# Plain fp32 matmuls in place of three-part split products for the input projections and the shared experts' up projections

### What is the reference?

```
h = layernorm(x) * (1 + ca) + sa
q, k, v = silu(h @ Wq.T), silu(h @ Wk.T), silu(h @ Wv.T)     # input projections
f, gate = log_sigmoid(h @ Wf.T), sigmoid(h @ Wg1.T @ Wg2.T)  # input projections
k = k / |k| per head
S[t] = exp(f[t]) * S[t-1] + k[t] v[t]^T;   o[t] = q[t] S[t]    # scan over the tokens
x = x + ga * (layernorm(o * gate) * ln_w) @ Wo.T
h = layernorm(x) * (1 + cb) + sb
shared = sum over 2 experts of (silu(h @ sw1.T) * (h @ sw3.T)) @ sw2.T   # shared up, shared down
routed = sum over the top 2 of 8 experts of weight * (silu(h @ w1.T) * (h @ w3.T)) @ w2.T
out = x + gb * (routed + shared)
```

### Which lines change?

`project` and `up` each issue one plain fp32 matmul where they issued `split3`; the weights are `watt` and a new buffer `w13` for the two shared experts, the moving operands `hT` and `h2T(b)`. All splits that only fed these are gone: `watt_hi`, `watt_lo`, `hT_hi`, `hT_lo`, `h2T_hi`, `h2T_lo`, and `w13_hi`, `w13_lo` for the shared experts (the eight routed ones are split as before, since the expert tiles still use them). `h2T` becomes two buffers, even and odd blocks, so `modulate_2(b)` now waits for the up projections of block b-2 and not for a split. `modulate_1(b)` now waits until the five projections of block b-1 have read `hT`. The order of the remaining calls is the same on each engine.

```diff
 # PE
-                    wait(pe, s_hT_hi, b + 1)
-                    wait(pe, s_hT_lo, b + 1)
+                    wait(pe, s_hT, b + 1)
...
-                split3(projected(b, n)[:, :], watt_hi[:, w, :], watt_lo[:, w, :], hT_hi[:, :], hT_lo[:, :]).then_inc(s_proj, 1)
+                pe.matmul(projected(b, n)[:, :], watt[:, w, :], hT[:, :], start=True, stop=True).then_inc(s_proj, 1)
...
-                    wait(pe, s_h2_hi, b + 1)
-                    wait(pe, s_h2_lo, b + 1)
+                    wait(pe, s_h2T, b + 1)
...
-                    ins = split3(pair_of(b, n)[j][:, :], w13_hi[:, e, w], w13_lo[:, e, w], h2T_hi[:, :], h2T_lo[:, :])
+                    ins = pe.matmul(pair_of(b, n)[j][:, :], w13[:, e, w], h2T(b), start=True, stop=True)
 # ACT
-                wait(act, s_hT_lo, b)
+                wait(act, s_proj, 5 * b)
                 act.activation(hT[:, :], abank[:, :], ACT.Identity, bias=shift1[:, b:b + 1], scale=scale1[:, b:b + 1]) \
                     .then_inc(s_hT, 1)
-                wait(act, s_hT, b + 1)
-                wait(act, s_proj, 5 * b)
-                act.activation(hT_hi[:, :], hT[:, :], ACT.Copy).then_inc(s_hT_hi, 1)
...
-                wait(act, s_h2_lo, b)
+                wait(act, s_f1, NF1 * (b - 1))
...
-            def split_h2(b):
-                wait(act, s_f1, NF1 * b)
-                wait(act, s_h2T, b + 1)
-                act.activation(h2T_hi[:, :], h2T[:, :], ACT.Copy).then_inc(s_h2_hi, 1)
 # POOL (and the calls of both in first_period, period and drain)
-            def split_h(b):
-                wait(pool, s_hT_hi, b + 1)
-                wait(pool, s_proj, 5 * b)
-                pool.tensor_tensor(hT_lo[:, :], hT[:, :], hT_hi[:, :].bitcast(F32), ALU.subtract).then_inc(s_hT_lo, 1)
-
-            def split_h2(b):
-                wait(pool, s_f1, NF1 * b)
-                wait(pool, s_h2_hi, b + 1)
-                pool.tensor_tensor(h2T_lo[:, :], h2T[:, :], h2T_hi[:, :].bitcast(F32), ALU.subtract).then_inc(s_h2_lo, 1)
 # DVE
-            dve.wait_ge(s_watt_hi, 1)
-            dve.tensor_tensor(watt_lo[:, :, :], watt[:, :, :], watt_hi[:, :, :].bitcast(F32), ALU.subtract) \
-                .then_inc(s_watt_lo, 1)
-            dve.wait_ge(s_hT_hi, 1)
-            dve.tensor_tensor(hT_lo[:, :], hT[:, :], hT_hi[:, :].bitcast(F32), ALU.subtract).then_inc(s_hT_lo, 1)
```

More of the change, by code:

```diff
@@ L152, in build @@
         watt = sb("watt", [P, 5, P])
-        watt_hi = sb("watt_hi", [P, 5, P], F32R)
-        watt_lo = sb("watt_lo", [P, 5, P], F32R)
         attw_sb = sb("attw_sb", [P, 4 * P + H + 1 + NEXP])
@@ L160, in build @@
         wo_c = sb("wo_c", [P, B, P])
-        w13_hi = sb("w13_hi", [P, NFF, NC * 2 * P], F32R)
-        w13_lo = sb("w13_lo", [P, NFF, NC * 2 * P], F32R)
+        w13 = sb("w13", [P, NSH, NC * 2 * P])
+        w13_hi = sb("w13_hi", [P, NEXP, NC * 2 * P], F32R)
+        w13_lo = sb("w13_lo", [P, NEXP, NC * 2 * P], F32R)
         w2_sb = sb("w2_sb", [P, NFF, NC, P])
@@ L178, in build @@
         hT = sb("hT", [P, TB])
-        hT_hi = sb("hT_hi", [P, TB], F32R)
-        hT_lo = sb("hT_lo", [P, TB], F32R)
         decay, gate, qT, vT = (sb(n, [P, 2, TB]) for n in ("decay", "gate", "qT", "vT"))
@@ L208, in build @@
         h2 = sb("h2", [P, 2, NT, ROW])
-        h2T_hi = sb("h2T_hi", [P, TB], F32R)
-        h2T_lo = sb("h2T_lo", [P, TB], F32R)
+        h2T_odd = sb("h2T_odd", [P, TB])
         hot = sb("hot", [P, 2, NT, NEXP], BF16)
@@ L219, in build @@
         work = sb("work", [P, NFF * TB])
-        w13 = work[:, 0:NSH * TB].rearrange("p (e n) -> p e n", n=TB)
         w13_in = work[:, (NFF - 2) * TB:].rearrange("p (e n) -> p e n", n=TB)
-        G, silu, shared, h2T = parts(work, NF1 * TB, NC * TB, TB, TB)
+        G, silu, shared, h2T_even = parts(work, NF1 * TB, NC * TB, TB, TB)
         G = G.rearrange("p (c n) -> p c n", n=TB)
@@ L420, in projected, with h2T @@
             return abank if b else (abank, bbank, at[1], obank, bbank)[n]
-        def raw_w13(e):
-            return w13[:, e, :] if e < NSH else w13_in[:, e % 2, :]
+        def h2T(b):
+            return (h2T_even, h2T_odd[:, :])[b % 2]
         ORDER = (1, 2, 3, 4, 0)
@@ L522, in _ @@
         def _(pe):
[L523 to L527, removed]
             def keep_busy(bank, n):
@@ L673, in logits @@
                 for t in range(NT):
-                    ins = pe.matmul(lg[:, t * NEXP:(t + 1) * NEXP], h2T[:, t * P:(t + 1) * P], rw_sb[:, :],
+                    ins = pe.matmul(lg[:, t * NEXP:(t + 1) * NEXP], h2T(b)[:, t * P:(t + 1) * P], rw_sb[:, :],
                                     start=False, stop=(t == NT - 1))
@@ L748, in _ @@
             warm(1)
-            pe.wait_ge(s_watt_hi, 1)
-            pe.wait_ge(s_watt_lo, 1)
+            pe.wait_ge(s_watt, 1)
             project(0, 0)
@@ L849, in _ @@
             pe.wait_ge(s_hrow, NB)
-            pe.wait_ge(s_w13_lo, NFF)
-            w_hi = w13_hi[:, NSH:, :].rearrange("p e n -> p (e n)")
-            w_lo = w13_lo[:, NSH:, :].rearrange("p e n -> p (e n)")
+            pe.wait_ge(s_w13_lo, NEXP)
+            w_hi = w13_hi[:, :, :].rearrange("p e n -> p (e n)")
+            w_lo = w13_lo[:, :, :].rearrange("p e n -> p (e n)")
             w_2 = w2_sb[:, NSH:, :, :].rearrange("p e c n -> p (e c n)")
@@ L1011, in modulate_2 @@
                 wait(act, s_hb, b)
-                wait(act, s_h2_lo, b)
+                wait(act, s_f1, NF1 * (b - 1))
                 bank = at[1] if b == NB - 1 else bbank
-                act.activation(h2T[:, :], bank[:, :], ACT.Identity, bias=shift2[:, b:b + 1], scale=scale2[:, b:b + 1]) \
+                act.activation(h2T(b), bank[:, :], ACT.Identity, bias=shift2[:, b:b + 1], scale=scale2[:, b:b + 1]) \
                     .then_inc(s_h2T, 1)
-            def split_h2(b):
-                wait(act, s_f1, NF1 * b)
-                wait(act, s_h2T, b + 1)
-                act.activation(h2T_hi[:, :], h2T[:, :], ACT.Copy).then_inc(s_h2_hi, 1)
             def take_rows(b):
@@ L1053, in split_w13 @@
                 for e in range(a, b):
-                    if e >= NSH:
-                        act.wait_ge(s_w13_in[e % 2], 16 * ((e - NSH) // 2 + 1))
-                    act.activation(w13_hi[:, e, :], raw_w13(e), ACT.Copy).then_inc(s_w13_hi, 1)
+                    act.wait_ge(s_w13_in[e % 2], 16 * ((e - NSH) // 2 + 1))
+                    act.activation(w13_hi[:, e - NSH, :], w13_in[:, e % 2, :], ACT.Copy).then_inc(s_w13_hi, 1)
             normalise_x1(0)
-            act.wait_ge(s_watt, 1)
-            act.activation(watt_hi[:, :, :], watt[:, :, :], ACT.Copy).then_inc(s_watt_hi, 1)
             act.wait_ge(s_ready, 1)
@@ L1258, in split_w13 @@
                 for e in range(a, b):
[L1259 to L1260 removed]
+                    pool.wait_ge(s_w13_hi, e - NSH + 1)
+                    pool.tensor_tensor(w13_lo[:, e - NSH, :], w13_in[:, e % 2, :], w13_hi[:, e - NSH, :].bitcast(F32), ALU.subtract) \
                         .then_inc(s_w13_lo, 1)
```

27 lines of the change are left out of this document (4 added, 23 removed).

### What did one profiled run look like?

One profiled execution on the slowest core, in us unless ns is written; L12 is line 12 of the kernel. 1 busy time (PEld: TensorE's weight loads), 2 busy tenths in 40 slices (PEclk: granted clock), 3 DMA queues, 4 the chain that ended last, 5 costly groups with the idle time before them and its releaser, 6 DMA issues. The chain is left out here.

```text
span 452.8 us, 8493 instructions
## 1 busy us (share of the span) xinstructions
PE 373.6 (83%) x2188; PEld 284.2 (63%) x2188; DVE 326.2 (72%) x940; ACT 197.5 (44%) x497; POOL 277.8 (61%) x365
## 2 busy tenths in 40 slices
PE   7778792948978878789778488797998999899875
PEld 3453351635755865667648357585887888788475
DVE  5699999768988969979799746452665666566635
ACT  3552443345355526543433241522554555455630
POOL 1063555584794866857848576772687787688600
PEclk8998997669989959969798867989999999999999
DMA  8953245423343433434433001131333233332196
GB/s 247 348 126 68 53 135 142 99 62 70 88 99 72 106 82 73 109 68 97 101 70 81 12 25 36 35 89 42 90 95 93 74 89 89 85 81 77 45 349 201
DMA packets 37024, 45.35 MB, mean 100 GB/s; under 512 B 5482, under 2 KB 22770, under 8 KB 36834
## 3 DMA queue, kind: packets, MB, share of 16 engines
q1 hardware_dynamic: 32658, 35.92, 31.4%
q0 software_dynamic: 4320, 8.89, 6.0%
HBM read 17.03 MB, written 12.03 MB: 64 GB/s over the span
## 5 line engine op out<-in xcount | busy, mean ns | idle before, releaser
L1218 POOL TENSOR_TENSOR qS<-S,qT 128x512 f32<-128x512 f32 x56 | 71.9, 1286 | 18.0 <-DVE S L1532 9.6
L1388 POOL DMA_INDIRECT y_dram<-S x71 | 70.7, 996 | 18.1 <-issue 16.3
L1240 POOL DMA_INDIRECT h_dram<-h,target_i x56 | 55.7, 994 | 15.4 <-issue 14.1
L1778 DVE COPY qS<-ff 128x256 f32<-128x256 f32 x71 | 30.1, 425 | 41.4 <-PE ff L877 41.4
L525 PE MATMUL ff<-h2T_hi,w_hi 128*128 128x512 f32 x64 | 32.8, 512 | 17.9 <-POOL h2T_lo L1211 8.6
L1519 DVE TENSOR_TENSOR at<-vs,obank 128x512 f32<-128x512 f32 x64 | 43.7, 683 | 3.0 <-DMA vs<-vT 2.0
L1040 ACT ACTIVATE work<-ff 128x512 f32<-128x512 f32 x32 | 19.0, 594 | 58.5 <-PE ff L527 57.7
L1172 ACT ACTIVATE S<-ff 128x256 f32<-128x256 f32 x71 | 27.3, 384 | 34.4 <-PE ff L870 34.4
L1532 DVE TENSOR_TENSOR_SCAN S<-decay,S,at 128x512 f32<-128x512 f32 x32 | 40.7, 1273 | 0.5
L1644 DVE TENSOR_TENSOR work<-ff,work 128x512 f32<-128x512 f32 x28 | 19.3, 689 | 29.0 <-ACT work L1040 28.8
L1532 DVE TENSOR_TENSOR_SCAN S<-decay,at 128x512 f32<-128x512 f32 x32 | 38.8, 1214 | 0.6
(11 more groups left out here) (267 smaller groups left out, 978.1 us busy)
## 6 DMA issues: line engine op xcount, KB each, us to landing
vs<-vT SPq DMA_DIRECT2D x64, 256.0 KB, 3.0
S<-h_dram SPq DMA_DIRECT2D x71, 64.5 KB, 1.8
xall<-in_x SPq DMA_DIRECT2D x8, 256.0 KB, 5.6
work<-in_w13T SPq DMA_DIRECT2D x8, 256.0 KB, 3.2
w_hi<-y_dram SPq DMA_DIRECT2D x8, 256.0 KB, 5.5
w_lo<-y_dram SPq DMA_DIRECT2D x8, 256.0 KB, 5.9
out<-xall SPq DMA_DIRECT2D x8, 256.0 KB, 2.8
w_sb<-in_w2T SPq DMA_DIRECT2D x1, 1280.0 KB, 7.1
```

The lines of the kernel that those rows point to most:

```text
L1218: pool.tensor_tensor(qS[:, v, :], S[:, v, :], qT[:, b % 2, :], ALU.mult).then_inc(s_qS, 1)
L1240: pool.indirect_dma_start(out=h_dram[:, :], out_offset=bass.IndirectOffsetOnAxis(ap=target_i[:, b % 2, k, t:t + 1], axis=0), in_=token_row ...
L1388: pool.indirect_dma_start(out=y_dram[:, :], out_offset=bass.IndirectOffsetOnAxis(ap=rows[:, u, P:P + 1].bitcast(I32), axis=0), in_=y_sb[:, ...
L1778: dve.tensor_copy(t_GT[:, u % RING, :], ff[2 + u % 2][:, 0:HID]).then_inc(s_tGT, 1)
```

### How fast was the old version?

| | us |
|---|---|
| median of 3 runs (lowest, highest) | 457.92 (456.97, 459.28) |
| the profiled execution, its own time | 454.67 |
| its span, first to last instruction | 452.8 |
| PE busy (share of the span) | 373.6 (83%) |
| DVE busy | 326.2 (72%) |
| POOL busy | 277.8 (61%) |
| ACT busy | 197.5 (44%) |
| mean granted TensorE clock (1 is 2.4 GHz, 0.5 is 1.2 GHz) | 0.909 |

### What was expected?

DVE was taken as the bound, with winnable gaps between 74 and 255 us and in the drain. 0 - 2.2 - 10.4 + 0 = -12.6, say -13 us: profile 454.67 to 441.7, median 457.92 to 445 us; range 437.5 to 457.

### What happened to the run time?

Faster: a run takes 4.1% less time than it did.

The changed kernel takes 438.69 us (median of 4 runs, 436.58 to 440.30), the kernel before 457.45 us beside it (455.05 to 459.28). The ratio is 0.959, with a 95% interval of 0.953 to 0.965: faster by 4%. The forecast was 445 us, with a range of 437.5 to 457. The profiled execution of the changed kernel took 440.30 us by itself, where the sum had given 441.7; its span is 438.5 us, 14.3 less than before.

The account below looks back on a forecast made before the run.

Parts of the forecast that it names:

- prologue, periods 0 and 1: Start of the kernel: DVE's first `update` still waits for `vs`, then no gaps; between 0 and -1.2 us, taken as 0.
- period 2: Waits of `gate_o` (-1.2 us) and `product(0, 0)` (-1.0 us) go; together -2.2 us.
- drain: Slower `up` groups against an earlier `scatter(7)`: +1.2 us at half clock, -2.2 at full, taken as 0.
- The price on PE: Each swapped product costs PE 0.17 us more at full clock, 0.43 at half; a plain one takes 0.86 or 1.72.
- rival 4: The plain product isn't 0.86 us in place, 0.1 us more: 447 to 450 us; chance 0.08.
- rivals 1 and 2: Clock falls as before in every period, 452 to 457 us, chance 0.16; PE becomes the bound, 459 to 468, chance 0.12.
- Rival 3: PE's clock holds everywhere: -19 us, 439 us; chance 0.14.
- the clock holds: Case for periods 3 to 7: all DVE waits for the silu go, 3.15 us a period, in 3.5 of five.
- the rest of 0.3: Periods 3 to 7: a small wait stays because `choose` needs the logits, 0.3 us a period.
- The clock falls: Other case for periods 3 to 7: only the wait of `product(b, 2)` is saved, 0.6 us a period.
- `vs` lands when the loads are through: Prologue: the transfer of `vs`, queued behind the prologue's loads, lands when those are through; DVE's first `update` waited 2.01 us.
- POOL's subtraction: Drain: without the subtraction for `h2T_lo` of block 7, POOL scatters 0.7 us after the row numbers; -1.5 us.

Follow-up runs that it names:

- e3: The kernel before with two extra plain matmuls on PE during the wait for the split ahead of `up(b, 0)`, blocks 0 to 5: 450.83 us, ratio 0.993.
- e5: The kernel of e4 with two extra plain matmuls on PE in the wait put back ahead of `up(b, 0)`: 448.34 us (one run).
- e8: The changed kernel with loads of `w13`, `w2`, two routed experts' weights and pad rows issued behind the first four `vs` transfers: 435.72 us, ratio 0.956.
- e7: The changed kernel with POOL's `query(0, 6)` made to wait until DVE has done `fold_gain_a`: 437.91 us, ratio 0.958.
- e6: The changed kernel with halves of `h2T` for blocks 0 to 5 still made, but neither waited for nor read: 438.58 us, ratio 0.962.
- e9: The changed kernel with block 7's halves of `h2T` still made in the drain, waited for and read by nobody: 441.24 us (one run).
- e10: The changed kernel with the additions of e7 and e8 together: 435.97 us, ratio 0.957.
- e4: The changed kernel with halves of `h2T` for blocks 0 to 5 still made and `up(b, 0)` waiting for them, unread: 451.03 us, ratio 0.991.

### Why was the prediction right where it was?

| stretch | forecast | profile to profile |
|---|---|---|
| prologue, periods 0 and 1 | 0 | +2.8 (73.60 to 76.43) |
| period 2 | -2.2 | -0.7 (33.74 to 33.03) |
| periods 3 to 6 (four fifths of -10.4) | -8.3 | -12.4 (121.2 to 108.8) |
| period 7 (the last fifth) | -2.1 | 0.0 (34.75 to 34.71) |
| drain | 0 | -3.3 (47.97 to 44.68) |
| tiles and end | 0 | -0.7 (141.54 to 140.87) |
| sum | -12.6 | -14.3 |

That the sum came so near is in part luck: in the table errors of +2.8, +1.5 and +2.1 us stand against -4.1, -3.3 and -0.7.

- **The price on PE** held: 1.79 us for two products where 1.72 was worked out; rival 4 fell, and rivals 1 and 2 as well, since PE's clock held in periods 3 to 6. Rival 3's 439 us is nearest to the median of 438.69, but by chance: its sum is -19 with the clock held everywhere, and the profiles give -14.3 with a clock that fell in periods 2 and 7.
- **Periods 3 to 7: right in mechanism, and near in size.** That DVE's waits for the silu would go, and where, came out, and so did the two cases. The forecast expected "the clock holds" in 3.5 of five periods; it came in four, periods 3 to 6. At its price, 3.15 less the rest of 0.3, four periods give 11.4 us; 12.4 were measured, 10.0 of them idle time of DVE. "The clock falls" came in period 7, where 0.3 (0.6 less the rest) were forecast and nothing was gained. The table spreads the sum over five equal periods and shows this as 4.1 us too little and 2.1 too much. What the experiments add is that the clock alone would not have done: with the wait left in, a period at full clock still takes 28.7 to 29.0 us (e3, e5). How the gain divides between the wait and the clock stays open within the bounds given at e3 and e5.
- **What the sum didn't have:** 2.4 us of DVE's busy time. The forecast named `query(i-1, 6)` behind `hT_lo` as held up, and gave it no price, because POOL had time. Its price was on DVE.
- **Prologue and periods 0 and 1: the term was 0 and measured +2.8.** The step "`vs` lands when the loads are through" was right (e8), but the first `update` came 1.23 us later than in the earlier trace rows. Over the eleven profiles without e8's move, these two among them, it started at 22.40 to 24.18 (22.40 in the changed kernel's second one), so part of the 1.23 is the spread of that landing; whether the earlier issue of `vs` makes it later on average stays open. 0.98 is `fold_gain_a` (e7). The last 0.62 is in period 1, where a copy to `rstd` took 1.02 us beside a query of POOL, and 0.18 in the kernel before.
- **Period 2: -2.2 forecast, -0.7 in this profile.** It comes in two forms: 31.5 to 32.1 us in e6, e8, e9 and the second profile of the changed kernel, which is the gain that was forecast, and 33.0 to 33.1 in e7, e10 and the first. The forms differ by PE's clock: in the three long ones it had fallen by the eight matmuls of the means on `og` (1.86 to 1.87 us), in the four short ones these ran at full clock (1.03 to 1.05), and `choose` waited 4.6 to 5.0 us in the one and 3.8 to 3.9 in the other. What makes the clock fall earlier in some wasn't found.
- **Drain: 0 forecast, between +1.2 and -2.2; measured -3.3, beyond both.** The clock came back earlier: `up(5, 2)` was still at half clock (its four records took 3.62 us), `up(5, 3)` at full (1.96), and over the whole drain the clock was 0.96 where it had been 0.85. From the start of `up(5, 2)` to that of `up(5, 3)` it is 10.2 us where it was 11.9, from there to `scatter(7)` 20.2 where it was 21.3, and from there to the first tile 14.6 where it was 15.3. On the first of these stretches the eight matmuls on `oc_sq` and the eight with `wo_c` took 1.03 and 1.14 us for 1.63 and 2.05, and the forecast had no term for them. POOL's subtraction was put at -1.5 and measured 0.94 at the first tile (e9), with the 2.2 us from `target` to scatter as read from the earlier trace rows. (The first tile of the kernel before starts at 311.26 us; the row of 312.40 there is the second.)
- **The median.** The sum was off by 1.4 us (441.7 for 440.30), the median by 6.3. Of the sum's steps the last one failed: 3.25 us were added because the profiled execution before lay so far below its median. But this is no property of the kernel. The runs of before spread from 449.94 to 462.86 us over the four comparisons, and the profiled execution after lay 1.6 above its own median.

### What carries over to other kernels?

A producer that only prepares operands costs what the consumer waits for it, not what it occupies: the same split cost 7.9 us in four periods with the wait (e4) and 0.6 without it (e6). When a change moves work on POOL's queue, list the DVE operations with both inputs in SBUF and see which of them POOL's operations now fall on. Ask of a wait that goes whether the clock holds behind it: in periods 3 to 6 it did, and they gained; in period 7 it fell, and nothing was gained. Work the sum out from profile to profile, and take the distance of a profile from the median as noise, not as a term.

### What did the runs show of the hardware?

In these traces a DVE operation with both inputs in SBUF stood still while a tensor_tensor ran that POOL had begun first: it took 1.21 us where it takes 0.67 alone, 1.67 where it takes 0.69, each time ending 0.54 to 0.55 us after POOL's operation. So did a copy: 1.02 us for 0.18, which ended 0.04 us after a query of POOL (period 1 of the changed kernel). A `scan` or an `update` of DVE, which reads one input from PSUM, showed nothing of it (scans of 1.21 and 1.25 us beside POOL's `hT_lo` in period 5 of the kernel before, where 1.21 and 1.27 are their means; an `update` of 0.69 us at 68.68 in the changed kernel, within a subtraction of POOL from 68.20 to 69.47). The Trainium skill ("SBUF — State Buffer", Who interferes with whom) states this as an exclusive lock of a port pair that DVE and GpSimd share, taken by a DVE instruction with two SBUF inputs against a GpSimd one that reads SBUF; the trace agrees in the two multiplications.

The clock, too, held better than expected once the matmuls around the wait were plain ones: in e4, with the same idle wait of 1.8 us ahead of `up(b, 0)` as in the kernel before, it was 1.00 in two of periods 3 to 6 and 0.94 in the other two, where the kernel before had 0.85 to 0.94. What in them made the difference wasn't found; and in period 7 of the changed kernel the clock fell without any wait for a split, after PE had idled 1.97 us for ACT's `xn`.
